# A fused attention and feed-forward layer: output weights loaded in three parts, the first loads in halves, and side work spread over the bias sums

**Profile.** The page is one execution under the profiler, slowest core; times in us unless marked ns, Lnnn a source line. Parts: engine busy times, 40 slices in busy tenths (PEclk is TensorE's granted clock), DMA queues, the critical chain, the costliest instruction groups (busy, mean ns, idle before and its releaser), DMA issues.

```text
span 1420.2 us, 29762 instructions; the slowest of 8 cores (1411.7 to 1420.2 us)
## 1 busy us (share of the span) xinstructions
PE 1226.2 (86%) x9988; PEld 605.5 (43%) x9988; DVE 831.2 (59%) x1173; ACT 833.2 (59%) x1058; POOL 171.7 (12%) x271
## 2 busy tenths in 40 slices
PE   4989999999999999999838874759899998899984
PEld 1444455555555555555414431324444443444441
DVE  0322246666565665756415444678887888887862
ACT  0135767878677787979716530446665555666542
POOL 3000000000000000000023332102111111211111
PEclk9999999999999999999769997979999999999997
DMA  9920235757535454534782144012222111222212
GB/s 138 154 68 1 46 102 180 227 179 213 157 116 143 116 151 105 164 117 137 196 225 66 56 121 101 0 31 52 53 65 55 45 45 45 60 49 71 45 45 60
DMA packets 113517, 142.02 MB, mean 100 GB/s; under 512 B 72288, under 2 KB 88672, under 8 KB 111712
## 3 DMA queue, kind: packets, MB, share of 16 engines
q1 hardware_dynamic: 101856, 118.62, 30.0%
q0 software_dynamic: 11376, 19.40, 9.2%
q10 hardware_dynamic: 144, 2.10, 0.5%
HBM read 125.94 MB, written 16.78 MB: 100 GB/s over the span
## 4 chain that ended last, share of the span: by engine, by line
PE 49%; DVE 19%; ACT 11%; issue 10%; DMA 7%; POOL 2%; DVEq 0%; ACTq 0%; POOLq 0%; SPq 0%
PE pf L500 14%; PE psS L552 11%; PE pf L510 9%; PE psA L578 8%; DVE absp L966 5%; ACT gt L719 4%; ACT sqj L726 4%; DMA xr<-xq 3%; PE psS L630 3%; DMA wo_s<-wo 3%; DVE gt L961 3%; DVE gt L963 3%; PE psA L648 2%; ACT q2b L711 2%; DVE gt L959 2%
## 5 line engine op out<-in xcount | busy, mean ns | idle before, releaser
L683 ACT ACTIVATE ptb<-psS 128x1024 bf16<-128x1024 f32 (+7 forms) x640 | 546.5, 875 | 243.2 <-PE psS L552 129.7
L578 PEld LDWEIGHTS psA<-vv,ptb 128*128 128x128 bf16 x4352 | 215.1, 98 | 153.3 <-issue 41.5
L630 PE MATMUL psS<-w1s,q1T 128*128 128x512 fp8e4 x1024 | 231.8, 383 | 35.2 <-DVE hp L934 32.4
L500 PE MATMUL pf<-xT,wkq_s 128*128 128x512 bf16 x768 | 238.8, 392 | 24.6 <-DMA xT<-xt 17.3
L648 PE MATMUL psA<-w2s,q2T 128*128 128x512 fp8e4 x1024 | 229.2, 383 | 30.9 <-DMA q2T<-q2b 30.9
L578 PE MATMUL psA<-vv,ptb 128*128 128x65 bf16 x4352 | 240.8, 195 | 16.1 <-DVE ptb L877 8.5
L552 PE MATMUL psS<-qT,kT 64*128 64x512 bf16 (+7 forms) x1280 | 228.7, 353 | 15.3 <-ACT ptb L683 11.6
L630 PEld LDWEIGHTS psS<-w1s,q1T 128*128 128x128 bf16 x1024 | 99.1, 99 | 165.2 <-issue 53.3
L648 PEld LDWEIGHTS psA<-w2s,q2T 128*128 128x128 bf16 x1024 | 100.2, 99 | 151.5 <-issue 36.2
L510 PE MATMUL pf<-wv_s,xT 128*128 128x512 bf16 x512 | 138.3, 388 | 8.1 <-DMA wv_s<-wv 4.0
L705 ACT ACTIVATE q<-gt,absp 128x1024 f16<-128x1024 bf16 x64 | 71.1, 1137 | 111.5 <-DVE absp L972 111.5
(11 more groups left out here) (84 smaller groups left out, 1020.3 us busy)
## 6 DMA issues: line engine op xcount, KB each, us to landing
stage<-w1t SPq DMA_DIRECT2D x64, 512.0 KB, 5.0
stage<-w2t SPq DMA_DIRECT2D x64, 512.0 KB, 5.1
xT<-xt POOLq DMA_DIRECT2D x8, 1024.0 KB, 41.4
wspill<-tern SPq DMA_DIRECT2D x64, 128.0 KB, 2.0
xr<-xq SPq DMA_DIRECT2D x16, 512.0 KB, 4.1
out<-xr SPq DMA_DIRECT2D x16, 512.0 KB, 2.9
wkq_s<-wkq POOLq DMA_DIRECT2D x8, 512.0 KB, 7.3
w1s<-wspill SPq DMA_DIRECT2D x4, 1024.0 KB, 16.9
```

What stands on the lines that cost most here:

```text
L500: i = e.matmul(bank[:, :], wkq[:, o:o + 128], x, start=(ec == 0), stop=(ec == EC - 1))
L578: i = e.matmul(psA[:, h * 512 + c * 65:h * 512 + (c + 1) * 65], ptb[:, po:po + 128], vv[:, vo + 65 * h:vo + 65 * (h + 1)], start=(kb == 0 ...
L630: r = e.matmul(psS[i % 2][:, nn * 512:(nn + 1) * 512], q1T[:, (t % 2) * E + k * 128:(t % 2) * E + (k + 1) * 128], w1s[:, c0:c0 + 512], sta ...
L683: e.activation(bass.AP(ptb, (g % 3) * 1024 + noff(g), [[3 * 1024, 128], [512, 2], [1, w]]), bass.AP(psS[g % 2], noff(g), [[1024, 128], [51 ...
```

**Old kernel.**

| | us |
|---|---|
| time, median of 3 runs (lowest, highest) | 1422.22 (1420.81, 1422.34) |
| profiled execution, its own time | 1421.72 |
| its span on the slowest core (all cores) | 1420.2 (1411.7 to 1420.2) |
| TensorE products busy | 1226.2 (86%) |
| VectorE busy | 831.2 (59%) |
| ScalarE busy | 833.2 (59%) |
| attention, from the first to the last step | about 44 to 838 |
| feed-forward part | about 880 to 1420 |

**Reference program.**

```python
# x: (4, 4096, 1024)
def attention(x):                      # 16 heads of 64, causal
    q, k, v = split(einsum('bse,ehd->bshd', x, qkv_w) + qkv_b)
    probs = softmax(where(mask, q @ k.T / sqrt(64), large_negative))
    return einsum('bqhd,hde->bqe', probs @ v, out_w) + out_b

def ffn(x):                            # 1024 -> 4096 -> 1024
    h = bitlinear(layernorm(x, ln1_w, ln1_b), w1, b1)
    h = layernorm(gelu(h), ln2_w, ln2_b)
    return bitlinear(h, w2, b2)
# bitlinear: activations rounded to 8 bits by each row's maximum,
# weights rounded to -1, 0, 1 by the mean of their magnitude
x = layernorm(x + attention(x))
x = layernorm(x + ffn(x))
```

**Modification.**

1. The output weights (`wo`, 8 parts of 128 rows) come in three transfers: parts 4 to 7 at the start of head pair 5, parts 0 and 1 at the start of pair 6, parts 2 and 3 where all eight came before. The O tiles sum the parts in the order 4, 5, 6, 7, 0, 1, 2, 3.
2. The first loads: half of the first K and Q weights (the K half), the first input group in two halves, the value weights in two halves, then the Q half, each half with its own semaphore. The input buffer holds each group of 512 rows in one piece, instead of two groups interleaved.
3. In a feed-forward round VectorE does one piece of side work behind each of the four bias sums, instead of two behind each of the first three and none behind the last.

```diff
-            def x_load(tg):
-                o = (tg // 2) * 8192 + (tg % 2) * 512
-                e.dma_start(bass.AP(xT, o, [[NTG * EC * 512, 128], [1024, EC], [1, 512]]),
-                            xt_d[tg, :, :]).then_inc(sem[f"d_x{tg}"], 16)
-
-            wkq_load(0)
-            x_load(0)
-            e.dma_start(wv[:, :], wv_d[0, :, :]).then_inc(sem["d_wv"], 16)
+            def x_load(tg):
+                o = tg * EC * 512
+                e.dma_start(xT[:, o:o + EC * 512], xt_d[tg, :, :]).then_inc(sem[f"d_x{tg}"], 16)
+
+            e.dma_start(wkq[:, 0:E], wkq_d[0, :, 0:E]).then_inc(sem["d_first_k"], 16)
+            for k in range(2):
+                c = k * EC * 256
+                e.dma_start(xT[:, c:c + EC * 256], xt_d[0, :, c:c + EC * 256]).then_inc(sem[f"d_x0{k}"], 16)
+            for k in range(2):
+                c = k * EC * 256
+                e.dma_start(wv[:, c:c + EC * 256], wv_d[0, :, c:c + EC * 256]).then_inc(sem[f"d_wv0{k}"], 16)
+            e.dma_start(wkq[:, E:2 * E], wkq_d[0, :, E:2 * E]).then_inc(sem["d_first_q"], 16)
             for tg in range(1, NTG):
                 x_load(tg)
             wkq_load(1)
...
+            def wo_load(p, n):
+                e.dma_start(bass.AP(wo, p * E, [[NP * E, 128], [E, n], [1, E]]),
+                            bass.AP(wo_d, p * 128 * E, [[E, 128], [128 * E, n], [1, E]])).then_inc(sem[f"d_wo{p}"], 16)
...
+                if (p, qb, kb) == (5, 0, 0):
+                    e.wait_ge(sem["fl_pe"], AT["V", 1, 31] + 1)
+                    wo_load(4, 4)
+                if (p, qb, kb) == (6, 0, 0):
+                    e.wait_ge(sem["fl_pe"], AT["Q", 6, 3] + 1)
+                    wo_load(0, 2)
...
             e.wait_ge(sem["fl_pe"], AT["Q", 7, 3] + 1)
-            e.dma_start(bass.AP(wo, 0, [[NP * E, 128], [E, NP], [1, E]]),
-                        bass.AP(wo_d, 0, [[E, 128], [128 * E, NP], [1, E]])).then_inc(sem["d_wo"], 16)
+            wo_load(2, 2)
...
                         for ec in range(EC):
+                            if (kind, a, b) == ("K", 0, 0) and ec % 4 == 0:
+                                e.wait_ge(sem[f"d_x0{ec // 4}"], 16)
...
                         for ec in range(EC):
-                            xo = (b // 8) * 8192 + ec * 1024 + (b % 8) * 128
+                            if (a, b) == (0, 0) and ec % 4 == 0:
+                                e.wait_ge(sem[f"d_wv0{ec // 4}"], 16)
+                            xo = (b // 4) * EC * 512 + ec * 512 + (b % 4) * 128
...
-                        e.wait_ge(sem["d_wo"], 16)
                         e.wait_ge(sem["fe_dve"], AT["T", 7, a // 4] + 1)
-                        for p in range(NP):
+                        for p in (4, 5, 6, 7, 0, 1, 2, 3):
+                            if p % 4 == 0 or p == 2:
+                                e.wait_ge(sem[f"d_wo{p}"], 16)
                             i = e.matmul(bank[:, :], attnT[:, p * TOK + a * 128:p * TOK + (a + 1) * 128],
-                                         wo[:, p * E + b * 512:p * E + (b + 1) * 512], start=(p == 0), stop=(p == NP - 1))
-                            if p == NP - 1:
+                                         wo[:, p * E + b * 512:p * E + (b + 1) * 512], start=(p == 4), stop=(p == 3))
+                            if p == 3:
                                 i.then_inc(sem["fl_pe"], 1)
...
                     for i in range(4):
                         sums(t + 1, i)
                         if t == 0 and i == 1:
                             for _ in second(0):
                                 pass
-                        elif i < 3:
-                            next(work, None)
+                        else:
                             next(work, None)
                 for _ in work:
                     pass
```

More of the change, by code:

```diff
@@ L282, in build_program @@
     names = (
-        "d_c d_wk0 d_wk1 d_wv d_wo d_x0 d_x1 d_x2 d_x3 d_x4 d_x5 d_x6 d_x7 d_st0 d_st1 d_st2 d_st3 d_sp0 d_sp1 d_sp2 d_sp3 "
+        "d_c d_wk0 d_wk1 d_wv d_wo4 d_wo0 d_wo2 d_first_k d_first_q d_wv00 d_wv01 d_x00 d_x01 d_x1 d_x2 d_x3 d_x4 d_x5 d_x6 d_x7 d_st0 d_st1 d_st2 d_st3 d_sp0 d_sp1 d_sp2 d_sp3 "
         "d_w1 d_w2 d_ob d_xr0 d_xr1 d_xr2 d_b1 d_b2 d_l1 d_l2 d_out0 d_out1 d_out2 d_q0 d_q1 d_q2 d_q3 "
@@ L487, in tiles @@
                     if kind in ("K", "Q"):
-                        e.wait_ge(sem[f"d_wk{a % 2}"], 16 * (a // 2 + 1))
                         if a == 0:
+                            e.wait_ge(sem["d_first_k" if kind == "K" else "d_first_q"], 16)
                             for tg in (b,) if kind == "K" else (2 * b, 2 * b + 1):
-                                e.wait_ge(sem[f"d_x{tg}"], 16)
+                                if tg > 0:
+                                    e.wait_ge(sem[f"d_x{tg}"], 16)
+                        else:
+                            e.wait_ge(sem[f"d_wk{a % 2}"], 16 * (a // 2 + a % 2))
                         for ec in range(EC):
+                            if (kind, a, b) == ("K", 0, 0) and ec % 4 == 0:
+                                e.wait_ge(sem[f"d_x0{ec // 4}"], 16)
                             o = (a % 2) * 2 * E + (0 if kind == "K" else E) + ec * 128
                             if kind == "K":
-                                xo = (b // 2) * 8192 + ec * 1024 + (b % 2) * 512
+                                xo = b * EC * 512 + ec * 512
                                 x = xT[:, xo:xo + 512]
                             else:
-                                x = bass.AP(xT, b * 8192 + ec * 1024, [[NTG * EC * 512, 128], [128, 8], [1, 64]])
+                                x = bass.AP(xT, 2 * b * EC * 512 + ec * 512, [[NTG * EC * 512, 128], [EC * 512, 2], [128, 4], [1, 64]])
                             i = e.matmul(bank[:, :], wkq[:, o:o + 128], x, start=(ec == 0), stop=(ec == EC - 1))
@@ L504, in tiles @@
                     elif kind == "V":
-                        e.wait_ge(sem["d_wv"], 16 * (a + 1))
-                        if a == 0:
+                        if a == 1:
+                            e.wait_ge(sem["d_wv"], 16)
+                        elif b >= 4:
                             e.wait_ge(sem[f"d_x{b // 4}"], 16)
                         for ec in range(EC):
-                            xo = (b // 8) * 8192 + ec * 1024 + (b % 8) * 128
+                            if (a, b) == (0, 0) and ec % 4 == 0:
+                                e.wait_ge(sem[f"d_wv0{ec // 4}"], 16)
+                            xo = (b // 4) * EC * 512 + ec * 512 + (b % 4) * 128
                             i = e.matmul(bank[:, :], xT[:, xo:xo + 128], wv[:, ec * 512:(ec + 1) * 512],
```

**Estimate beforehand.** Two waits were taken to be on the path: TensorE's for the output weights, with the residual as next limit, and for the value weights at the start. 1422.2 - 20 - 2 - 0 = 1400 us, between 1394 and 1408.

**After the run.** New time over old: 0.9845, so faster.

The kernel after takes 1399.01 us (median of 4 runs, 1397.75 to 1402.37). The ratio to the kernel before is 0.9845, with a 95% interval of 0.9826 to 0.9864: 22.0 us less. The profiled execution took 1398.61 us. Some runs of every kernel fall into a slower state, in which the cores of one die show a lower granted clock, so every median and ratio here is of fast runs alone.

What follows compares the result with a forecast made beforehand.

Steps and rivals of the forecast that it cites:

- the output weights: Before the first output tiles: loading three quarters earlier ends TensorE's 25.63 us wait for their one transfer; about 20 us less.
- the start: First value products: halves let four run early, the rest some 2 us sooner, bounded by the next input group; 2 us.
- VectorE's pieces: Feed-forward rounds: earlier bias sums give ScalarE nothing, as it runs without a gap and isn't waiting for them; 0 us.
- The next limit: First output tile: residual's transfer and GpSimd's bias sum, ending at 716 to 718 instead of 722.6; first eviction about 717.
- everything behind keeps its pace: After the first eviction, order and pace stay the same, so the earlier eviction takes about 20 us off.
- The other side: Early weight transfers delay feed-forward weights and VectorE's evictions, residual waits as long; 22 us lost, about 1426; slower 0.02.

**Why the prediction was right, but for one step.**

**The whole.** Forecast were 1400 us by a sum of 20 us for the output weights, 2 us for the start and 0 for VectorE's pieces. The time is 1399.01 us. That the two agree within 1 us is in part luck, as two errors cancel: alone, the three changes gave 17.8 us instead of 20, about 1 (not told from none) instead of 2, and 4.4 instead of 0. These make 23.3 in sum, against 22.0 by the ratio of the whole.

**The main cause.** The kernel is faster mostly because TensorE no longer waits for the output weights. Before, they lay over buffers in use until late, and their one transfer was issued into the stretch where 8 MB of feed-forward weights also began to come. It landed after 38.7 us, and TensorE stood still for 25.63 us. With three quarters of them loaded in the two head pairs before, that wait is gone: on the slowest core the first output product starts at 705.52 instead of 731.99, and the load in parts, alone, took the kernel to 1404.41 us (ratio 0.9875). It is the earliness and not the division that does it: the same three transfers, all issued at the old place, left 21.0 us of waits and a ratio of 0.9991 (0.9981 to 1.0), since each output tile sums all eight parts.

**The next limit.** The forecast named the residual's transfer and the bias sum that follows it, done at 716 to 718, and with them a first eviction at about 717. On the core that was the slowest before, the bias sum ended at 715.45 and VectorE evicted at 715.55; on the slowest core after, the sum began at 714.66 and VectorE evicted at 717.10, after waiting 11.83 us for it. On the mean of the cores the first eviction came 21.1 us earlier, of which 1.9 stood already at the issue of the last weights, so only about 19 of the 25.63 us came back at first. That everything behind keeps its pace held as well: from the first eviction to the first feed-forward product it took 144.6 us before and 144.3 after. With the load in parts alone it took 146.5, and there 1.8 us were lost again. Most of it lies in three of the eight cores, where the stretch up to the last attention product took 101 to 104 us instead of 95 to 99. The profiled run was itself 2.0 us above that kernel's median, so it can be a difference between runs; which it is stays open.

What the forecast left out is that this residual wait is not a limit of its own. With the first three residual transfers put ahead of the feed-forward weights, the first row tile was finished 4.9 us earlier, the third no earlier, and the time stayed (0.9846 against 0.9845). The fourth residual tile, issued at 718.58, then stood behind the second feed-forward weights, and as GpSimd does its bias sum ahead of the power (the inverse root of the variance) that the next norm needs, VectorE waited 8.24 us in front of the second row tile. This is the behaviour that the Trainium skill gives in "DMA: Bandwidth & Descriptors", section "Queues, rings and completion order": on each DMA engine a ring's descriptors are taken in order. The trace agrees so far: in that kernel the fourth residual transfer took 10.7 us to land and the two after it, with no weights ahead of them, 3.5; the last of the weights had landed 1.2 us before the fourth. Whether later issue of the second feed-forward weights would free more wasn't tried.

**The start.** Forecast were 2 us, four products early and the rest about 2 us sooner, bounded by the next input group. On the mean of the cores the value products from the fifth on came 3.6 us earlier, more than forecast, and the next input group took part of it back with a wait of 1.59 us, as forecast. Most of the 3.6 us has a source that the forecast didn't name: TensorE's very first product came at 13.45 instead of 16.94, as it now needs only the first halves, while the waits for the value weights, 2.9 us in one before, were 2.6 in two. The loads no longer set that first start: on the slowest core the first half of the input landed at 11.16, and TensorE began only when GpSimd's clears of buffers had ended, at 13.09, though no run moved these clears. The first scores come 1.5 us earlier, and with these loads changed alone the end came 1.5 us earlier in one profiled run, the fastest of its kernel; by the time alone (ratio 0.9992, 0.9981 to 1.0003) such a gain can't be told from none.

**The step that failed.** The forecast counted 0 us for spreading VectorE's side work over the bias sums, because in a feed-forward round ScalarE runs without a gap from VectorE's scale to its last square and waits for no bias sum. That is true of the rounds it was read from: they are 30.73 us long before and after. But it was taken for all rounds, and the first one is built otherwise. There the second norm of row tile 0 stands in VectorE's order right behind the second bias sum of row tile 1, and ScalarE has no rounding to do until that norm and its scale are done. So what VectorE does between the first and the second bias sum delays the whole chain, as far as it goes on past the end of the products that the second sum needs. Two pieces stood there and one stands now, behind which VectorE waits 0.40 us for those products. The distance from the first bias sum to the second norm fell from 8.03 to 4.65 us, and ScalarE's wait for the second bias sum from 4.44 to 1.06 us. Up to 1.74 of these 3.38 us are a collision with GpSimd (last section). This wait stood in the trace of the kernel before: all 13.5 us that ScalarE lost there to bias sums lay in four waits in front of the steady rounds. One piece behind each bias sum alone made the kernel 4.4 us faster (ratio 0.9969, 0.9957 to 0.9981), and done in the first round only, 2.8 us (0.998, 0.997 to 0.9989). Of the later rounds four that took 30.85 us take 30.73, with this change alone too: 0.5 us in all. One of 31.38 us takes 31.10 in the whole change, but that isn't the pieces' doing, as with them alone it took 31.37 and with either of the other two parts alone 31.1.

**The other side.** The forecast's way to a slower kernel was that the early transfers hold up the staged feed-forward weights in the attention. From the first scores to the last issue of output weights it took 647.5 us before, 647.1 after and 648.1 with the load in parts alone; nothing that reaches the end shows there. The 1426 us given for that case don't follow from the forecast's own sum either: with the 22 us lost the time is the 1422.2 of before.

**To carry to other kernels.**

Look for a transfer issued where a buffer comes free and needed soon after, and check what else is queued in the same stretch; if part of its target is free earlier, loading that part then takes it both off the wait and out of the crowded stretch, while dividing it at the same place gains next to nothing when each consumer needs all parts. Behind a removed wait stands another with a fraction of its length: name it, and test whether it is a limit or only hands the time on to the next transfer. A zero read from the steady round of a loop doesn't cover the first round, where the order of the side work can lie on the chain.

**What the runs showed of the hardware.**

In the kernel before, one of the 15 instructions that take the mean from a row tile of x1 took 2.28 us where the median is 0.54 us; it was the one in the first feed-forward round, and all eight cores have it. On the slowest core GpSimd's sum of 1024 columns began at 912.87 and ended at 915.00; VectorE's instruction began at 913.01, inside it, and ended at 915.29. With one piece behind each bias sum the two no longer meet, and the longest of the 15 takes no more than 0.55 us. So up to 1.74 of the 3.38 us won there belong to this meeting and not to the piece's own work. The Trainium skill has the mechanism in "SBUF — State Buffer", section "Who interferes with whom": a tensor_scalar in a two-port mode and a GpSimd instruction need the same pair of ports, and whichever comes second is blocked until the first is done. The trace agrees, as VectorE's instruction ended 0.29 us behind GpSimd's; no run here put the collision back by itself.

The granted clock from the first long reduction to the end was 0.966 before (mean of the cores) and 0.949 with the whole change. It was 0.948 with one piece of side work behind each bias sum alone, 0.965 with that in the first round only, and 0.966 with either of the other two parts alone. So the lower clock comes with the placing of VectorE's side work in the later rounds, and it cost nothing that shows, as the rounds took 30.73 us at either; why it falls is open.
